# Expert part of an attention and mixture-of-experts kernel: x transposed by VectorE in 32x32 blocks instead of TensorE

### Which function is being tuned?

```
# x, ctx: (8, 256, 512); experts E = 32, H = 512, I = 192, TOP_K = 8
x = x + xattn(layernorm(x), ctx, ...)          # attention part, one step for each of 8 batches
xt = layernorm(x).reshape(2048, 512)
routing_weights = softmax(xt @ gate_w.T)
top_w, top_idx = top_k(routing_weights, 8)     # full_w: the eight kept, normalised, else 0
g = silu(einsum('th,ehi->eti', xt, w_gate))
u = einsum('th,ehi->eti', xt, w_up)
y = einsum('eti,eih->eth', g * u, w_down)
x = x + einsum('eth,te->th', y, full_w)
```

### What does the change do?

- A tile of x is loaded in five transfers, issued by SyncE up to eight tiles ahead: four that each put 128 columns of all rows on 32 partitions (pieces of 512 bytes), and one for the 33 values behind each row. VectorE transposes the tile in blocks of 32x32, from SBUF to SBUF, and the splits read SBUF instead of PSUM. TensorE's four transposes a tile are gone.
- The rows of the gate and up weights are ordered on the host as the new transpose orders x, and gate and up lie side by side; the last 64 rows of the down weights are stored twice. An expert is loaded in two transfers instead of five, issued by ScalarE from the fifth expert on.
- The splits of the first two experts' weights move into the attention part: gate and up from GpSimd, down from the end of that part, both to ScalarE and VectorE. SyncE loads the third and fourth expert earlier.
- One of the stretches of matmuls that keep TensorE's clock up is 10 long instead of 20.

```diff
-    WARM, WARM_FIRST = 20, 28
+    WARM, WARM_OUT, WARM_FIRST = 20, 10, 28
-        xg = x_all[:, 0:9, :].rearrange("p g t -> p (g t)")[:, 0:SLOTS * RW].rearrange("p (s w) -> p s w", s=SLOTS)
+        xg = x_all[:, 0:SLOTS, :]
+        xb = x_all[:, SLOTS:SLOTS + 2, :]
+        xw = x_all[:, SLOTS + 2, 0:SLOTS * (E + 1)].rearrange("p (s w) -> p s w", s=SLOTS)
...
+        def load_raw(eng, e, s):
+            eng.dma_start(w_raw[:, s, 0:GU_END].rearrange("p (c i) -> p c i", c=HC),
+                          w_gate_up[bass.ds(e, 1), :, :, :].rearrange("a c p i -> p (a c) i")).then_inc(S["raw_loaded"], 16)
+            eng.dma_start(w_raw[:, s, GU_END:WCOLS].rearrange("p (c h) -> p c h", h=H),
+                          w_down[bass.ds(e, 1), :, :, :].rearrange("a c p h -> p (a c) h")).then_inc(S["raw_loaded"], 16)
...
+            def load_tile(eight, k):   # SyncE
+                n, i = divmod(k, SLOTS)
+                sp.reg_load(row_reg, x_row[0:1, bass.ds(SLOTS * eight + k, 1)])
+                row = sp.snap(row_reg, min_val=0, max_val=SPARE)
+                if is_before(eight, k, TOPK):
+                    sp.wait_ge(last_scattered[TOPK - 1 - k], 16 * (U + (TOPK - 1 - k < LATE)))
+                else:
+                    sp.wait_ge(S["act_ready"], SLOTS * (eight + n - 1) + i + 1)
+                rows = x_sorted[bass.ds(row, P), :]
+                for g in range(HC):
+                    sp.dma_start(xg[G * g:G * g + G, i, :].rearrange("t (b f) -> t b f", b=HC),
+                                 rows[:, g * P:(g + 1) * P].rearrange("(b t) f -> t b f", t=G)).then_inc(xg_loaded[i], 16)
+                sp.dma_start(xw[:, i, :], rows[:, H:RW]).then_inc(xg_loaded[i], 16)
...
-            split_gate_up(0, 0)        # GpSimd
-            split_gate_up(1, 1)
...
+                    if not old:        # ScalarE, attention step 1; (0, 0) in step 0
+                        split_gate_up_hi(1, 1)
+                        split_down_hi(1, 1)
...
+                if not is_before(eight, k, 2):   # ScalarE, each tile
+                    e, h = split_at(act_e, split_reg[s])
+                    with act_e.If(e > 1):
+                        with act_e.If(e < E - 2):
+                            wait_apart(act_e, "act_passed", (S["gate_up_ready"], e + 1), (S["down_ready"], e + 1), (S["raw_loaded"], 32 * e + 64))
+                            act_e.reg_alu(coming_reg, split_reg[s][1], 2, ALU.add)
+                            load_raw(act_e, act_e.snap(coming_reg, min_val=0, max_val=E - 1), h)
...
-                load_tile(eight, k + AHEAD, row_reg)
...
+            def transpose_x(eight, k):   # VectorE
+                n, i = divmod(k, SLOTS)
+                if not is_before(eight, k, 2):
+                    dve.wait_ge(S["xT_lo_ready"], SLOTS * eight + k - 1)
+                dve.wait_ge(xg_loaded[i], 16 * LOADS * (eight + n + 1))
+                dve.transpose(xb[:, i % 2, :].rearrange("p (c b t) -> p b c t", c=HC, b=HC), xg[:, i, :]).then_inc(S["xT_ready"], 1)
...
-                dve.tensor_tensor(xT_lo[:, s, :], bank[s][:], xT_hi[:, s, :].bitcast(F32), ALU.subtract).then_inc(S["xT_lo_ready"], 1)
+                dve.tensor_tensor(xT_lo[:, s, :], xb[:, s, :], xT_hi[:, s, :].bitcast(F32), ALU.subtract).then_inc(S["xT_lo_ready"], 1)
...
-                transpose_x(eight, k + 2)    # TensorE, each tile
...
+    def by_chunk(w):   # host
+        e, h, i = w.shape
+        return w.reshape(e, 4, h // P, P // 4, i).transpose(0, 2, 1, 3, 4).reshape(e, h // P, P, i)
```

More of the change, by code:

```diff
@@ L36, in build @@
 def build(nc, x, ctx2, theta_w, theta_b, phi_w, phi_b, g_w, g_b, gamma, beta, out_w, out_b,
-          gate_w, w_gate, w_up, w_down, out):
+          gate_w, w_gate_up, w_down, out):
     NB, D, T = x.shape
     L = theta_w.shape[0]
-    E, H, I = w_gate.shape
+    E, HC, _, I = w_gate_up.shape
+    H, I = HC * P, I // 2
     U = D // P
@@ L43, in build @@
     TC = T // P
-    HC = H // P
     I2 = I - P
     VARH_AFTER = 2
-    WARM, WARM_FIRST = 20, 28
+    WARM, WARM_OUT, WARM_FIRST = 20, 10, 28
     LATE = 6
@@ L54, in build @@
     LEAST = TOK * TOPK // P
-    AHEAD = 5
     SLOTS = 8
+    G = 32
+    LOADS = HC + 1
+    assert TOPK == SLOTS and G * HC == P
     NTX = NT + SLOTS
@@ L183, in build @@
         next_expert = sb("next_expert", [1, NTX], I32)
-        act_needs = sb("act_needs", [1, NTX, 3], I32)
+        act_needs = sb("act_needs", [1, NTX, 2], I32)
         dve_needs = sb("dve_needs", [1, NTX, 3], I32)
@@ L207, in build @@
         turn_cmp_ready turns_ready row_f_ready rows_ready split_found tables_ready
-        gate_up_hi gate_up_ready down_hi down_ready xT_done xT_hi_ready xT_lo_ready gu_done sil_ready act_ready
+        gate_up_hi gate_up_ready down_hi down_ready xT_ready xT_hi_ready xT_lo_ready gu_done sil_ready act_ready
         actT_done aT_hi_ready aT_lo_ready y_done y_evac dve_passed pool_passed act_passed sp_passed""".split()
@@ L296, in load_batch @@
                 sp.dma_start(ctx_all[:, bass.ds(U * b, U), :], ctx_v[:, bass.ds(U * b, U), :]).then_inc(S["batch_loaded"], 16)
[L298 to L305, removed]
             def store_rows(b):
@@ L314, in _ @@
             load_batch(1)
-            load_raw(0, 0)
+            load_raw(sp, 0, 0)
             sp.wait_ge(S["batch_loaded"], 64)
             load_batch(2)
-            sp.wait_ge(S["raw_loaded"], 80)
-            load_raw(1, 1)
+            sp.wait_ge(S["raw_loaded"], 32)
+            load_raw(sp, 1, 1)
             sp.wait_ge(S["batch_loaded"], 96)
@@ L331, in _, with load_early @@
             sp.dma_start(x_sorted[SPARE:SPARE + P, :], pad_rows[:]).then_inc(S["pad_zeroed"], 16)
[L333 to L338, removed]
+            def load_early(e):
                 sp.wait_ge(S["gate_up_ready"], e - 1)
                 sp.wait_ge(S["down_ready"], e - 1)
-                sp.wait_ge(S["raw_loaded"], 80 * e)
-                sp.wait_ge(S["xT_done"], 2 * e - 1)
-                load_raw(e, e % 2)
@@ L345, in _ @@
[L345 to L348, removed]
+                sp.wait_ge(S["raw_loaded"], 32 * e)
+                load_raw(sp, e, e % 2)
+            with sp.Fori(NB - 4, NB - 2) as b:
+                store_rows(b)
+            load_early(2)
+            with sp.Fori(NB - 2, NB) as b:
+                store_rows(b)
@@ new lines, in _ @@
+            load_early(3)
+            sp.dma_start(out[TOK:TOK + P, :], zero_rows).then_inc(S["rows_stored"], 16)
+            sp.wait_ge(S["pad_zeroed"], 32)
+            sp.wait_ge(S["rows_ready"], 1)
+            sp.wait_ge(S["rows_stored"], 16 * (NB + 1))
+            for u in range(U):
+                sp.wait_ge(S[f"scattered{u}"], 16 * (TOPK * (NB - 1) - LATE * u))
+            row_reg = sp.alloc_register("x_row")
+            def load_tile(eight, k):
[11 more added lines that the diff above has]
+                sp.dma_start(xw[:, i, :], rows[:, H:RW]).then_inc(xg_loaded[i], 16)
@@ L351, in _ @@
+            for k in range(SLOTS + 2):
+                load_tile(0, k)
+            sp.wait_ge(S["tables_ready"], 1)
+            turns = load_turns(sp)
+            with sp.Fori(1, NT // SLOTS) as eight:
+                with sp.If(2 * eight < turns):
+                    for k in range(2, 6):
+                        load_tile(eight, k)
+                with sp.If(2 * eight + 1 < turns):
+                    for k in range(6, 10):
+                        load_tile(eight, k)
             wait_added(sp, "sp_passed")
@@ L394, in step @@
                     scatter(b - 2, 1, 0, TOPK)
[L396 to L403, removed]
-            split_gate_up(0, 0)
-            split_gate_up(1, 1)
             with pool.Fori(2, NB - 2) as b:
@@ L488, in keep_rows, with split_down_hi, split_gate_up_hi @@
                 act_e.activation((last_rows if is_last(b) else xn2_kept)[:, u, 0:H], xn2[:, u, :], ACT.Copy).then_inc(S[f"xn2_kept{u}"], 1)
+            def split_down_hi(e, h):
+                wait_apart(act_e, "act_passed", (S["raw_loaded"], 32 * (e + 1)))
+                act_e.activation(split_cols(w_hi, h, GU_END, WCOLS), split_cols(w_raw, h, GU_END, WCOLS), ACT.Copy).then_inc(S["down_hi"], 1)
+            def split_gate_up_hi(e, h):
+                wait_apart(act_e, "act_passed", (S["raw_loaded"], 32 * (e + 1)))
+                act_e.activation(split_cols(w_hi, h, 0, GU_END), split_cols(w_raw, h, 0, GU_END), ACT.Copy).then_inc(S["gate_up_hi"], 1)
             def step(b, old, prev, cur, nxt, nxt2):
@@ L548, in step @@
                     keep_rows(b - 1, 0)
+                elif cur:
+                    split_gate_up_hi(0, 0)
+                    split_down_hi(0, 0)
             run_steps(act_e, step)
             act_e.activation(act_table[:, 1:2], eps[:], ACT.Silu)
[L554 to L572, removed]
-            split_reg = split_registers(act_e)
[L574 to L583, removed]
+            split_reg = split_registers(act_e)
+            coming_reg = act_e.alloc_register("coming")
```

(71 more changed lines are left out.)

### What did one profiled run look like?

How to read it: one execution, slowest core, us unless ns; L and a number is a source line. 1 busy time by engine, 2 the same in 40 slices (tenths; PEclk the granted TensorE clock), 3 DMA queues, 4 the chain that set the end, 5 groups by cost and what they waited for, 6 DMA issues and landing times.

```text
span 819.3 us, 19734 instructions
## 1 busy us (share of the span) xinstructions
PE 767.7 (94%) x4214; PEld 652.6 (80%) x4215; DVE 483.6 (59%) x1317; ACT 449.3 (55%) x1019; POOL 371.3 (45%) x297
## 2 busy tenths in 40 slices
PE   7899998988659999999999999999999999999994
PEld 5455554556658989999999999999999998999993
DVE  4677885776716555555556546555665556555551
ACT  1455555553316555666566555666666566556652
POOL 1604776677773334443344333343334333344433
PEclk9899999998769999999999999999999999999998
DMA  8424779996789999999998899999999999999776
GB/s 267 125 77 161 265 274 388 376 374 245 263 292 228 206 234 199 207 215 212 207 205 199 199 210 201 204 248 203 216 204 247 207 206 204 242 198 210 151 135 112
DMA packets 108647, 180.52 MB, mean 220 GB/s; under 512 B 10416, under 2 KB 43952, under 8 KB 108624
## 3 DMA queue, kind: packets, MB, share of 16 engines
q0 software_dynamic: 30976, 73.48, 39.9%
q1 hardware_dynamic: 54448, 64.01, 24.8%
q10 hardware_dynamic: 23200, 42.77, 21.2%
HBM read 93.09 MB, written 87.13 MB: 220 GB/s over the span
## 4 chain that ended last, share of the span: by engine, by line
PE 79%; POOL 6%; issue 4%; DMA 4%; DVE 3%; ACT 1%; ACTq 0%; POOLq 0%; DVEq 0%; SPq 0%
PE bank L1191 12%; PE bank L1192 12%; PE bank L1195 12%; PE bank L1145 8%; POOL x_sorted L381 6%; PE bank L1168 4%; PE bank L1169 4%; PE bank L1170 4%; PE bank L1171 4%; PE bank L1172 4%; PE bank L1019 3%; DMA x_sorted<-xn_kept,slots 3%; PE bank L1151 2%; PE bank L1152 2%; PE bank L1043 1%
## 5 line engine op out<-in xcount | busy, mean ns | idle before, releaser
L438 POOL DMA_INDIRECT out_dram<-ctx_all,tile_token x144 | 223.4, 1552 | 346.7 <-ACT ctx_all L600 191.9
L1191 PE MATMUL bank<-w_hi,xT_hi 128*128 x576 | 196.5, 341 | 4.5 <-issue 3.5
L1192 PE MATMUL bank<-w_lo,xT_hi 128*128 x576 | 195.3, 339 | 0.0
L381 POOL DMA_INDIRECT x_sorted<-xn_kept,slots x112 | 114.5, 1022 | 74.8 <-issue 66.0
L608 ACT ACTIVATE probT<-bank 128x192 f32<-128x192 f32 x144 | 47.1, 327 | 152.5 <-PE bank L1195 137.0
L1195 PE MATMUL bank<-w_hi,xT_lo 128*128 x576 | 124.4, 337 | 0.0
L1191 PEld LDWEIGHTS bank<-w_hi,xT_hi 128*128 128x128 f32 x576 | 109.2, 190 | 16.8 <-issue 10.8
L600 ACT ACTIVATE ctx_all<-bank 128x512 f32<-128x512 f32 x144 | 86.1, 598 | 64.9 <-PE bank L1172 64.9
L1192 PEld LDWEIGHTS bank<-w_lo,xT_hi 128*128 128x128 f32 x576 | 109.3, 190 | 4.4
L917 DVE TENSOR_TENSOR xT_lo<-bank,xT_hi 128x512 fp32r<-128x512 f32 x146 | 100.4, 688 | 17.0 <-ACT xT_hi L587 16.4
L1195 PEld LDWEIGHTS bank<-w_hi,xT_lo 128*128 128x128 f32 x576 | 102.9, 190 | 0.0
(11 more groups left out here) (199 smaller groups left out, 1196.3 us busy)
## 6 DMA issues: line engine op xcount, KB each, us to landing
x_all<-x_sorted ACTq DMA_DIRECT2D x149, 272.5 KB, 4.6
w_raw<-in_L_ffn_w_gate_dram SPq DMA_DIRECT2D x32, 384.0 KB
w_raw<-in_L_ffn_w_up_dram SPq DMA_DIRECT2D x32, 384.0 KB
x_sorted<-pad_rows SPq DMA_DIRECT2D x1, 8720.0 KB, 54.5
w_raw<-in_L_ffn_w_down_dram SPq DMA_DIRECT2D x32, 256.0 KB
w_raw<-in_L_ffn_w_down_dram SPq DMA_DIRECT2D x64, 128.0 KB
x_all<-in_x_dram SPq DMA_DIRECT2D x8, 512.0 KB, 4.6
ctx_all<-in_ctx_dram SPq DMA_DIRECT2D x8, 512.0 KB, 6.6
```

Source lines behind the costliest of these rows:

```text
L381: pool.indirect_dma_start(out=x_sorted, out_offset=bass.IndirectOffsetOnAxis(ap=to[:, u, k:k + 1], axis=0), in_=rows[:, u, :], in_offset=N ...
L438: pool.indirect_dma_start(out=out, out_offset=bass.IndirectOffsetOnAxis(ap=tile_token[:, k:k + 1], axis=0), in_=y_sb[:, i, :], in_offset=N ...
L1191: pe.matmul(out_gu, xT_hi[:, s, c * P:(c + 1) * P], gate_up(w_hi, c), start=(c == 0), stop=False)
L1192: pe.matmul(out_gu, xT_hi[:, s, c * P:(c + 1) * P], gate_up(w_lo, c), start=False, stop=False)
```

### How fast was the old version?

| | before |
|---|---|
| time, median of 3 runs | 822.75 us (822.53 to 824.84) |
| profiled execution's own time | 821.38 us |
| its span | 819.3 us |
| PE busy | 767.7 us (94%) |
| PEld busy | 652.6 us (80%) |
| DVE busy | 483.6 us (59%) |
| ACT busy | 449.3 us (55%) |
| POOL busy | 371.3 us (45%) |
| DMA moved | 180.52 MB in 108647 packets, mean 220 GB/s |

### Faster or slower?

Run time went up by 5.7%.

The changed kernel takes 871.37 us (863.26 to 876.65), the kernel before, timed beside it, 822.91 us: a ratio of 1.0568, 95% interval 1.0531 to 1.0605. It is slower by 5.7%.

What follows compares the result with a forecast made beforehand. TensorE was taken to bound the expert part, at 3.92 us a tile; DMA work near 3.6 us would replace it, gaining some 0.3 us a tile, 144 x 0.3 = 43 us: 778 us, range 750 to 815.

Steps and rivals of the forecast that it cites:

- the splits and the warming: Splits moved to the attention part and the shorter warming of TensorE's clock: expected to come out nearly even.
- 0.50 us a tile off TensorE: Expert part: taking x's four transposes off TensorE saves 0.50 us a tile, 72 us over 144 tiles, all on the path.
- 3.0 us a tile: VectorE's work with the transpose added: 2.27 us a tile before, about 3.0 after, below the 3.42 TensorE would need.
- The small pieces of x: x's DMA loads: 640 packets a tile instead of 143, five for each row costing 150 ns, about a row's present cost.
- the strong way to a slower kernel: DMA queues: at 50 ns a small packet, x takes 2.0 us a tile, queues need 4.5, time about 900 us.
- The new limit, DMA work of some 3.6 us a tile: DMA work stays near 3.6 us a tile and replaces TensorE as the limit, leaving some 0.3 us gained a tile.
- VectorE would run late on those tiles: On tiles that also split weights, VectorE runs late and costs some of the gain; no size given.

### Why was the prediction wrong?

The prediction was 778 us, in a range of 750 to 815; the changed kernel takes 871.4 us, where the kernel before takes 822.9.

- **The main cause was left out of the sum.** The change puts the issue of each expert's weights at the head of one of ScalarE's tiles, behind a wait for VectorE's split, and everything behind it in ScalarE's program waits too. At each of 28 issues ScalarE stood still for 4.9 us in the mean, 2.6 us until VectorE had done the low split of the down weights and 2.3 us with the issuing, while products lay ready for its silu. TensorE then ran dry and its clock in the stretch from 320 to 790 us fell from 1.00 to a mean of 0.97. Three tiles behind an issue took 14.5 us instead of 10.5, together 112 us. With the same issue placed one tile later, where VectorE has already finished, and the tiles otherwise as they were (eleven small activations ahead of them keep ScalarE's loop near its old place), the kernel took 799.1 us: 72 us came back with the wait. With the transposes put back on TensorE and the issue left on ScalarE, it took 865.4 us, so the new transposes are not what made it slower. The prediction reckoned TensorE, VectorE and the DMA engines, and named only the splits and the warming as the rest, which it took to be nearly even; in the kernel before SyncE stood at the same kind of wait for 343 of the 470 us from 320 to 790 and held up nothing but the loads of weights, and the same wait on ScalarE was never priced.
- **"0.50 us a tile off TensorE" was right as a mechanism, and large.** Undisturbed tiles follow each other after 3.47 us instead of 3.92. With the transposes alone moved to VectorE and all loads left as they were, the kernel took 797.3 us, 2.8% less than before (with x in whole rows, so that its products are of x in another arrangement).
- **VectorE was sized rightly.** The estimate for its transpose was 0.69 us, from another operation over 128x512; it took 0.711 us. Its 3.0 us a tile came to 318.4 us over about 107.5 tiles between 320 and 790 us, 2.96 us.
- **The small pieces of x were sized rightly, and the strong way to a slower kernel was the wrong one.** The estimate was some 30 ns a packet; it was 28.4% x 470 us x 16 engines / 77106 packets = 27.7 ns. With x in whole rows, in two fifths of the packets (and the products of x in another arrangement), the time was 868.5 us, ratio 1.0573 against 1.0568. That price of 900 us came near the result for a reason that the runs refute.
- **The new limit, DMA work of some 3.6 us a tile, is not shown, and the waits speak against it.** With the issue one tile later the DMA engines were busy for 97% of the stretch from 320 to 790 us, and over the whole run the tiles came 3.81 us apart in the mean. But in that stretch no transpose waited for x, ScalarE waited 0.3 us in all for weights and VectorE 4.4 us for other transfers. The time lost lies around the experts' weights: three tiles behind an issue took 11.9 us instead of 10.5. The issuing on ScalarE is not needed for such a loss: with the transposes alone moved, where ScalarE issues no weights, the tiles came 3.77 us apart, and 4.6 us passed in the mean between the second and the third silu behind the start of a split of gate and up weights. That fits the prediction's remark that VectorE would run late on those tiles. Which engine holds the last 21 us between 778 and 799 was not tried.
- **Warming and early splits** made no difference that the wrong sign could rest on: the first silu came at 230.1 us instead of 239.4 in the profiled runs. In six other kernels with the same start it came between 227.3 and 242.2 us, so a gain is likely but its size is not shown.

### What carries over to other kernels?

When a transfer's issue moves from an engine that only issues to one that computes, price the wait in front of it: it stops everything behind it in that engine's order, even when the engine is busy for only half the time. Put such an issue where the thing it waits for is already done, and read the cost from the tiles just behind it, since averages of busy time (here 50% for ScalarE) do not show it. Giving the issue to an engine that only issues is not free either if that engine already has a stream with a deadline: when SyncE, which issues five transfers of x a tile, issued the weights as well, it needed 4.8 us a tile for issuing, and the kernel took 929.3 us.

### What was not expected of the hardware?

- With the issue one tile later, but ScalarE's loop beginning about a dozen instructions earlier in its program, ScalarE stood still once in every turn of eight tiles, up to 9.0 us, with 108 packets on the instruction queue, and the kernel took 926.1 us. With twelve small activations ahead of the loop instead of one, the same loop needed 18 packets and the kernel took 799.1 us: 127 us for the place of a loop. The Trainium skill, page "Runtime: NRT & Kernel Launch", section "Instruction fetch mechanics", says that a taken branch to a target outside the two pages at hand must fetch that page before execution goes on. The traces agree with it in the stop at each turn and in the packets; where the pages' borders lay in this program no run here shows.
- Issuing alone can be the limit. In the changed kernel SyncE's five transfers for a tile of x followed those of the tile before after 3.1 us where they came closest. With the weights, and the test for them, in the same stream this was at least 4.0 us and 4.81 us in the mean between 320 and 790 us, and in that stretch SyncE waited for nothing. VectorE's transposes then waited 93.5 us for x and the kernel took 929.3 us, with the DMA engines busy for only 82%.
